# Light matrices folded during the attention rounds, the gating row kept in memory, routing scores two per round

**Profiler page.** One profiled execution on the slowest core, in us unless ns is written; L12 is line 12 of the kernel. 1 busy time (PEld: TensorE's weight loads), 2 busy tenths in 40 slices (PEclk: granted clock), 3 DMA queues, 4 the chain that ended last, 5 costly groups with the idle time before them and its releaser, 6 DMA issues.

```text
span 890.3 us, 15249 instructions; the slowest of 8 cores (883.2 to 890.3 us)
## 1 busy us (share of the span) xinstructions
PE 747.4 (84%) x4600; PEld 372.2 (42%) x4674; DVE 504.6 (57%) x1362; ACT 418.3 (47%) x802; POOL 85.5 (10%) x140
## 2 busy tenths in 40 slices
PE   0755858899999999999568988679999999999995
PEld 0732434454555555544233333234444444444442
DVE  3337748778777788999868898886410201000010
ACT  1132246777878887777655566445134200233000
POOL 7021000001000000000101111101220001000001
PEclk9998889999999999999979899899999999999998
DMA  8999996227999800000512555443899412200113
GB/s 155 173 158 179 233 232 163 96 82 136 106 107 108 109 1 13 25 25 25 179 36 114 200 221 212 156 189 143 195 207 162 99 24 28 44 1 1 24 24 47
DMA packets 39729, 98.59 MB, mean 111 GB/s; under 512 B 5473, under 2 KB 5729, under 8 KB 39650
## 3 DMA queue, kind: packets, MB, share of 16 engines
q0 software_dynamic: 23328, 52.70, 37.9%
q1 hardware_dynamic: 16130, 44.90, 13.9%
q10 hardware_dynamic: 192, 0.02, 0.0%
HBM read 104.14 MB, written 39.85 MB: 162 GB/s over the span
## 4 chain that ended last, share of the span: by engine, by line
PE 61%; issue 10%; another core or an unknown queue 9%; DVE 9%; ACT 4%; DMA 4%; SPq 1%; DVEq 1%; ACTq 0%; POOLq 0%
PE pX L1414 6%; PE pCR L1414 6%; PE pVA L1233 5%; PE pVB L1235 5%; PE pCR L1277 5%; PE pX L1277 5%; DMA x<-x_in 4%; PE pVB L1430 3%; PE pCB L1430 3%; PE pCA L1429 3%; PE pVA L1429 3%; ACT ob L532 3%; PE pX L1351 2%; PE pT L1339 1%
## 5 line engine op out<-in xcount | busy, mean ns | idle before, releaser
L1235 PE MATMUL pVB<-WVb,hT 128*128 128x512 bf16 x256 | 98.6, 385 | 0.7 <-issue 0.6
L1233 PE MATMUL pVA<-WVb,hT 128*128 128x512 bf16 x252 | 97.1, 385 | 0.3 <-DVE big L1018 0.3
L1277 PE MATMUL pX<-OWb,ob 128*128 128x512 bf16 x256 | 64.3, 391 | 10.0 <-DVE OWb L916 8.4
L1170 DVE TENSOR_TENSOR h<-pVA,Rb 128x512 f32<-128x512 f32 x4 | 2.8, 692 | 108.9 <-PE pVB L1432 108.9
L1277 PE MATMUL pCR<-OWb,ob 128*128 128x512 bf16 x256 | 61.6, 384 | 0.0
L1414 PE MATMUL pX<-OWb,x 128*128 128x512 bf16 x253 | 60.3, 379 | 0.2
L1414 PE MATMUL pCR<-OWb,x 128*128 128x512 bf16 x249 | 59.8, 379 | 0.4
L661 ACT ACTIVATE WVb<-pX,hcol 128x512 bf16<-128x512 f32 x16 | 11.0, 688 | 89.8 <-PE pX L1414 89.8
L532 ACT ACTIVATE ob<-pX,bvF 128x128 bf16<-128x128 f32 x128 | 36.5, 368 | 25.9 <-PE pX L1261 25.9
L1277 PEld LDWEIGHTS pX<-OWb,ob 128*128 128x128 bf16 x256 | 25.1, 99 | 44.0 <-issue 16.3
L624 ACT COPY OWb<-pT 128x1024 bf16<-128x1024 bf16 x32 | 32.3, 1010 | 20.8 <-PE pT L1339 17.9
(11 more groups left out here) (338 smaller groups left out, 1787.7 us busy)
## 6 DMA issues: line engine op xcount, KB each, us to landing
x<-x_in SPq DMA_DIRECT2D x32, 512.0 KB, 10.8
y<-x SPq DMA_DIRECT2D x32, 512.0 KB, 3.6
x<-wmod POOLq DMA_DIRECT2D x24, 512.0 KB, 50.4
d_hw<-hw POOLq DMA_DIRECT2D x4, 2048.0 KB, 52.8
x<-d_hw POOLq DMA_DIRECT2D x4, 2048.0 KB, 11.3
x<-hw POOLq DMA_DIRECT2D x4, 2048.0 KB, 37.5
d_h<-ob SPq DMA_DIRECT2D x20, 256.0 KB, 2.1
WVb<-WV POOLq DMA_DIRECT2D x4, 512.0 KB, 41.3
```

Source lines behind the costliest of these rows:

```text
L1233: e.matmul(T["pVA"], T["hT"][:, j * 128:(j + 1) * 128], T["WVb"][:, j * 1024: j * 1024 + 512], start=(j == 0), stop=(j == 7))
L1235: m = e.matmul(T["pVB"], T["hT"][:, j * 128:(j + 1) * 128], T["WVb"][:, j * 1024 + 512: (j + 1) * 1024], start=(j == 0), stop=(j == 7))
L1277: m = e.matmul(T[bank], T["outT"][:, j * 128:(j + 1) * 128], T["OWb"][:, j * 1024 + half * 512: j * 1024 + half * 512 + 512], start=(j == ...
```

**Starting point.**

- time, median of 3 (lowest to highest): 891.04 us (891.03 to 892.4)
- profiled execution: 891.82 us, span of its slowest core 890.3 us
- spans of the eight cores: 883.2 to 890.3 us
- busy: TensorE matmul, VectorE, ScalarE: 747.4, 504.6, 418.3 us (84, 57, 47%)
- chain that ended last: PE 61%, issue 10%, DVE 9%, ACT 4%, DMA 4%

**Computes.**

```python
mod = (silu(c) @ wmod).reshape(8, 6, 1, -1)
sa, ca, ga, sb, cb, gb = (mod[:, i] for i in range(6))
ga, gb = [(2 * (g >= 0) - 1) * maximum(abs(g), 0.25) for g in (ga, gb)]
h = layernorm(x) * (1 + ca) + sa
x = x + ga * attn(h)       # exp gates, cumulative sums over the tokens, values, output projection
h = layernorm(x) * (1 + cb) + sb
x = x + gb * ffn(h)        # below

def feed_forward(x, gamma, w1, b1, w2, b2):
    return gelu(rms_norm(x, gamma) @ w1 + b1) @ w2 + b2
light_out = feed_forward(x, light...)              # all tokens, hidden width 512
s = einsum('bnd,d->bn', x, routing_token)
scores = coor_descent(s, k=1152, n_iters=50)       # iterative scaling of the scores
sel_scores, sel_idx = top_k(scores, 1024)
heavy_out = zeros.at[sel_idx].set(feed_forward(x[sel_idx], heavy...))   # hidden width 4096
ffn = light_out + heavy_out
```

**Change tried.** The light matrices are loaded (and cast) straight into the space of x chunks 28 to 31 after round 8, folded by VectorE in rounds 11 to 15, stored to memory with the folded bias and the gating row, and loaded back around the transition. Chunks 27 to 31 load after that store, and the casts of the heavy matrix start without waiting for the x loads. Row sums and squares of chunks 12 to 15 move a round or more later; the scores of chunks 0 to 6 are spread over rounds 5 to 8; the gating row is made in four quarters. The first four light transposes get four banks and stand ahead of the last output projection; VectorE copies the fourth. The second normalisation of the first eight chunks starts a round earlier. The DMAs of the routing's operand move from ScalarE's queue to SyncE's; 27 routing steps instead of 36 stand ahead of the first light addition.

```diff
-PRE_AT = 23
+PRE_AT = 22
+    T["lwb"] = xv(11264, 4096).bitcast(BF16)          # space of x chunks 28 to 31
-    T["hl"] = (T["hbf"], T["hT"], T["outT"], T["outbf"])
+    T["hl"] = (T["hbf"], T["hT"], T["cvt"], T["outbf"])
+    T["ltp"] = (T["pT"], T["pTOT"].bitcast(BF16), T["pVA"].bitcast(BF16), T["pVB"].bitcast(BF16))
 # SyncE
     e.wait_ge(S["mod_mm"], 6)
+    load_x(NEARLY + 8)
     e.wait_ge(S["folded"], 8)
-    for c in range(NEARLY + 8, NCH - 1):
-        load_x(c)
-    e.wait_ge(S["gbb"], 2)
-    load_x(NCH - 1)
+    load_x(NEARLY + 9)
+    e.wait_ge(S["gbb"], 1)
+    e.dma_start(T["lb2f"], T["lb2"]).then_inc(S["lb2"], 16)
+    e.wait_ge(S["lwf"], 13)
+    e.dma_start(T["d_lw"], T["lwb"]).then_inc(S["lst"], 16)
+    e.dma_start(T["d_lb"], T["lbb"]).then_inc(S["lst"], 16)
+    e.dma_start(T["d_gb"], T["h2x"]).then_inc(S["lst"], 16)
+    e.wait_ge(S["lst"], 48)
+    for c in range(NEARLY + 10, NCH):
+        load_x(c)
...
+    e.wait_ge(S["es"], 1)
+    for q in range(4):
+        e.dma_start(T["es32"][:, q * 32:(q + 1) * 32], T["es"][q * 32:(q + 1) * 32, :]).then_inc(S["es32"], 16)
+    e.wait_ge(S["s1"], NCH)
+    e.dma_start(T["GBb2"], T["d_gb"]).then_inc(S["gbl"], 16)
 # GpSimd
-    for k in range(NXS):
-        e.wait_ge(S["x", k], 16 * (NCH // NXS))
+    e.wait_ge(S["mod_mm"], 6)
+    e.dma_start(T["lwb"][:, 0:4096]..., T["lw1"]...).then_inc(S["lw1"], 16)
+    e.dma_start(T["lwb"][:, 4096:8192]..., T["lw2"]...).then_inc(S["lw2"], 16)
     for p in range(4):
         e.dma_start(T["d_hw1"][...], T["hw1"][...], max_dma_last_dim=CAST_RUN).then_inc(S["cast1"], 16)
-    e.dma_start(T["d_lw1"], T["lw1"], max_dma_last_dim=CAST_RUN).then_inc(S["cast2"], 16)
-    e.dma_start(T["d_lw2"], T["lw2"], max_dma_last_dim=CAST_RUN).then_inc(S["cast2"], 16)
...
     e.wait_ge(S["vals"], NCH)
-    e.wait_ge(S["cast2"], 32)
+    e.wait_ge(S["lst"], 48)
+    e.dma_start(T["v_lw1b"], T["d_lw"][:, 0:4096]).then_inc(S["lw1"], 16)
...
+    e.wait_ge(S["rl1"], 16)
+    e.dma_start(T["v_lw2b"], T["d_lw"][:, 4096:8192]).then_inc(S["lw2"], 16)
 # ScalarE, in round c
+        for n in SQUARES_AT[c]:
+            row_squares(n, sum(map(len, SUMS_AT[:c])))
+        for n in SUMS_AT[c]:
+            row_sum(n, sum(map(len, SQUARES_AT[:c + 1])))
         if late:
             second_var(c - 3)
-        if NBN <= c + 8 < NCH:
-            row_squares(c + 8)
-        if NBN <= c + 9 < NCH:
-            row_sum(c + 9)
 # ScalarE, at the transition
     second_var(NCH - 2)
+    for c in range(3):
+        stage_h(c)
     second_var(NCH - 1)
     second_rstd(1)
-    e.activation(T["GBb2"], T["h2x"], AF.Copy, scale=2.0).then_inc(S["gb_ev"], 1)
     e.activation(T["es"], T["tF"], AF.Exp).then_inc(S["es"], 1)
-    e.wait_ge(S["es"], 1)
-    for q in range(4):
-        e.dma_start(T["es32"][...], T["es"][...]).then_inc(S["es32"], 16)
...
-    for c in range(4):
-        stage_h(c)
 # where the work is placed
+SCORE_AT = [[] for _ in range(NCH)]
+for _n in range(NCH - 2):
+    SCORE_AT[max(_n + 2, MOD_AT + 2 + (_n + 1) // 2)].append(_n)
+SUMS_AT = [[], [], [], [], [12], [13], [14, 15]] + [[c + 9] if c + 9 < NCH else [] for c in range(7, NCH)]
+SQUARES_AT = [[], [], [], [], [], [12], [13], [14, 15]] + [[c + 8] if c + 8 < NCH else [] for c in range(8, NCH)]
+GAIN_AT = {8: (0, 1), 9: (2,), 10: (3,)}
+FOLD_AT = 11
-PRE_POPS = 36
+PRE_POPS = 27
-HEAVY_AT = 27
+HEAVY_AT = DIG_SLOT + 13
 # VectorE
+    def fold_first(s):
+        ...
+        w = T["lwb"][:, s * 512:(s + 1) * 512]
+        e.tensor_scalar(w, w, T["lgc"][:, s:s + 1], None, ALU.mult).then_inc(S["lwf"], 1)
+    def fold_second(s):
+        ...
+        w = T["lwb"][:, 4096 + s * 1024: 4096 + (s + 1) * 1024]
+        e.scalar_tensor_tensor(w, w, 2.0, T["h2x"], ALU.mult, ALU.mult).then_inc(S["lwf"], 1)
...
+        if FOLD_AT <= c < FOLD_AT + 4:
+            fold_second(c - FOLD_AT)
+        if c == FOLD_AT + 4:
+            fold_bias()
         weighted(c)
...
-        while c >= MOD_AT + 2 and scored <= c - 2:
-            score(scored)
-            scored += 1
+        for n in SCORE_AT[c]:
+            score(n)
         if c >= 1:
             residual_a(c - 1)
+        if FOLD_AT <= c < FOLD_AT + 4:
+            fold_first(2 * (c - FOLD_AT))
+            fold_first(2 * (c - FOLD_AT) + 1)
...
     second_mean(NCH - 1)
+    e.wait_ge(S["l_tp"], 4)
+    e.wait_ge(S["o_b"], NCH)
+    e.tensor_copy(T["hTg"][0]..., T["ltp"][3]...).then_inc(S["l_hT"], 1)
     score(NCH - 1)
...
-    for s in range(8):
-        w = T["v_lw1b"][:, s * 512:(s + 1) * 512]
-        e.tensor_scalar(w, w, T["lgc"][:, s:s + 1], None, ALU.mult).then_inc(S["lwf"], 1)
-    e.tensor_tensor(T["lb2gb"], T["lb2f"], T["GBb2"][0:1, 0:1024], ALU.mult).then_inc(S["lb2g"], 1)
-    for s in range(4):
-        w = T["v_lw2b"][:, s * 1024:(s + 1) * 1024]
-        e.tensor_tensor(w, w, T["GBb2"], ALU.mult).then_inc(S["lwf"], 1)
     second_scale(NPRE + 1)
     second_shift(NPRE + 1)
     pop(PRE_POPS)
 # TensorE
     heads_turn(NCH - 1)
-    out_project(NCH - 1)
...
     for n in range(4):
         light_transpose(n)
+    out_project(NCH - 1)
     light_w1(0, 0)
```

More of the change, by code:

```diff
@@ L64 @@
     "dve", "act",
-    "gb_ev", "lb2g", "lwf", "es_in", "es", "es32", "rt_v", "rt_t", "rt_own", "rt_hot", "rt_list", "cast1", "cast2",
+    "gbl", "lst", "lwf", "es_in", "es", "es32", "rt_v", "rt_t", "rt_own", "rt_hot", "rt_list", "cast1",
     "l_tp", "l_hT", "l_w1", "l_gel", "l_w2", "l_xo",
@@ L125, in _declare @@
     d("d_h", [N, D], BF16, kind="Internal")
-    d("d_lw1", [D, DL], BF16, kind="Internal")
-    d("d_lw2", [DL, D], BF16, kind="Internal")
+    d("d_lw", [128, 8192], BF16, kind="Internal")
+    d("d_lb", [1, D], BF16, kind="Internal")
+    d("d_gb", [128, D], kind="Internal")
     d("d_hw1", [D, DH], BF16, kind="Internal")
@@ L169, in _declare @@
     T["wq"] = tuple(xv(1024 * k, 1024).bitcast(BF16) for k in range(8))
[L170 to L182, removed]
+    T["wmb"] = {"ga": xv(11264, 4096).bitcast(BF16), "cb": xv(0, 4096).bitcast(BF16),
+                "sb": xv(4096, 4096).bitcast(BF16), "gb": xv(11264, 4096).bitcast(BF16)}
+    T["lwb"] = xv(11264, 4096).bitcast(BF16)
+    T["csb"] = xv(8192, 512).bitcast(BF16)
+    T["v_rr"] = xv(8704, 128)
+    T["v_ncr"] = xv(8832, 32)
+    T["trigp"] = xv(8864, 40)
+    T["cvec"] = xv(8904, 8)
+    T["csil"] = xv(8912, 4).bitcast(BF16)
+    T["modF"] = xv(8920, 16)
+    T["modFb"] = xv(8936, 4).bitcast(BF16)
+    T["v_GAb"] = xv(9216, 1024)
+    T["v_gm"] = xv(10240, 1024)[:, 0:512]
+    T["v_gs"] = xv(10240, 1024)[:, 512:1024]
+    T["lbb"] = T["v_gm"].bitcast(BF16)[0:1, :]
     T["argr"] = T["h2x"]
@@ L187, in _declare @@
     T["rtb"] = T["h2"]
-    T["lb2gb"] = T["cvt"][0:1, :]
+    T["lb2gb"] = T["outT"][0:1, :]
     T["hb2b"] = T["h2x"].bitcast(BF16)[0:1, 0:1024]
@@ L192, in _declare @@
     T["jkD"], T["jkA"], T["jkB"] = bigh[:, 2048:3072], T["outbf"], bigh[:, 3072:4096]
-    T["lb2f"] = T["big1"][0:1, 1024:2048]
+    T["lb2f"] = T["h2"][0:1, :]
     T["h2t"] = (T["h2"], T["h2x"])
@@ L298, in sp_program @@
         load_x(c)
+    e.dma_start(T["hcol"], T["lghgF"]).then_inc(S["rt_lg"], 16)
     e.wait_ge(S["mod_mm"], 6)
+    load_x(NEARLY + 8)
     e.wait_ge(S["folded"], 8)
-    for c in range(NEARLY + 8, NCH - 1):
+    load_x(NEARLY + 9)
[7 more added lines that the diff above has]
+    for c in range(NEARLY + 10, NCH):
         load_x(c)
-    e.wait_ge(S["gbb"], 2)
-    load_x(NCH - 1)
-    e.dma_start(T["hcol"], T["lghgF"]).then_inc(S["rt_lg"], 16)
     def spill(n):
@@ L311, in reload @@
         if n < 4:
-            done, count = (("hn_tp", NCH), ("vals", NCH), ("o_b", NCH), (f"sp{(NPRE - 1) % 4}", 16 * ((NPRE - 1) // 4 + 1)))[n]
+            done, count = (("hn_tp", NCH), ("vals", NCH), ("cum", NCH), (f"sp{(NPRE - 1) % 4}", 16 * ((NPRE - 1) // 4 + 1)))[n]
             e.wait_ge(S[done], count)
@@ L317, in reload @@
         e.dma_start(T["hl"][n % 4], T["d_h"][n * 128:(n + 1) * 128, :]).then_inc(S[f"rl{n % 4}"], 16)
-    for n in range(NPRE):
+    for n in range(NPRE - 1):
         spill(n)
-    for n in range(4):
+    reload(0)
+    reload(1)
+    spill(NPRE - 1)
+    reload(3)
+    reload(2)
+    for n in range(4, NPRE):
         reload(n)
-    e.wait_ge(S["s1"], NCH)
-    e.wait_ge(S["sq2"], NCH)
-    e.dma_start(T["lb2f"], T["lb2"]).then_inc(S["lb2"], 16)
+    e.wait_ge(S["o_b"], NCH)
+    e.dma_start(T["lb2gb"], T["d_lb"]).then_inc(S["lb2"], 16)
+    e.wait_ge(S["kk_d"], NCH)
     e.dma_start(T["lists"], T["c_lists"]).then_inc(S["jsh"], 16)
     e.dma_start(T["jsh"], T["c_jsh"]).then_inc(S["jsh"], 16)
-    for n in range(4, NPRE):
-        reload(n)
+    e.wait_ge(S["es"], 1)
[3 more added lines that the diff above has]
+    e.dma_start(T["GBb2"], T["d_gb"]).then_inc(S["gbl"], 16)
     for c in range(NCH):
@@ L372, in pool_program @@
     load_mod("gb", 5)
-    for k in range(NXS):
-        e.wait_ge(S["x", k], 16 * (NCH // NXS))
+    e.wait_ge(S["mod_mm"], 6)
```

(128 more changed lines are left out.)

**Estimate beforehand.** The slowest link of TensorE's chain was taken to set the pace in the attention rounds. From 891 us, 12 (early rounds) and 7.5 (transition) came off and 2.5 (late transfers, VectorE work) went on: 874 us, range 865 to 884.

**Effect.** The edit cost 0.87% of the run time.

| | before | after |
|---|---|---|
| median of 5 runs (lowest to highest) | 891.76 us (891.03 to 892.4) | 897.85 us (896.58 to 904.75) |
| ratio to before, 95% interval | | 1.0087 [1.0062, 1.0111] |
| span of the core that is read here (core 4) | 890.3 us | 897.4 us |
| spans of the eight cores | 883.2 to 890.3 us | 882.1 to 903.2 us |

A forecast was written before the change was run, and what follows sets the result against it.

The forecast's parts named there:

- the first light matmul no longer waits for a chain of copies and should start some 10 us sooner: Transition: folds leave VectorE, so the first light matmul starts some 10 us sooner; part of the transition's 7.5 us.
- as forecast (9): Transition: the first light addition was estimated to come 9 us before its earlier 467.40 us.
- The early rounds, "Sum: 12 us": Rounds 3 to 8: about 8 us from chunk 12's later row sum, 5 from moved scores, 1 given away in round 8.
- The light matrices may miss round 11 and chunk 27 its row sum: Rounds 11 to 18: extra VectorE work and transfers meeting busy DMA engines; 2.5 us lost on both.
- The routing steps behind the first addition, 1.5 us: Light rounds: nine routing steps move behind the first addition, one more slow round for a fast one; 1.5 us back.
- The strongest way to slower: Saturated DMA engines: folds wait 8 us, chunk 27 comes 15 us late, wmod's rows eat the early gain; 897 us, slower 0.04.

**Why the prediction was wrong.**

The forecast was 874 us, faster with chance 0.93. The kernel became 0.87% slower [0.62, 1.11], some 24 us from the forecast.

- **The step that failed, and the main cause of the outcome: "the first light matmul no longer waits for a chain of copies and should start some 10 us sooner".** It took the four transposes, put ahead of the last output projection, as free of waits. The third needs chunk 2 back from memory. On core 4 its reload was issued 9.7 us behind the gates of round 31, after a spill and another reload, and landed when TensorE had been idle for 5.18 us (4.6 to 8.4 us over the eight cores); the projection stood behind it in program order and started 19.0 us behind those gates instead of the 11.5 us of before, at the lower clock. So the first light matmul came 3 us sooner behind round 31 and not 10. With the projection alone put back ahead of the transposes the ratio fell from 1.0087 to 0.9974: 10 us, more than the whole loss. In that run the first light addition did come 10 us sooner behind round 31 (36.3 against 46.3 us), as forecast (9). So the mechanism of the gain was right, and one operand of the reordered work, which the diff shows as a reload with waits of its own, was not followed to its landing.
- **Not in the sum at all: the heavy transposes**, which make the operand of the heavy layer's first matmuls. The diff moves them one light round later, to the last four rounds. The first heavy matmul then waits 2.2 to 2.6 us for the last copy on every core, where it had waited for nothing, and on the three of the eight cores where the clock falls in that wait the first eight matmuls take 3.0 to 3.5 us instead of 1.89. With the projection put back, putting the heavy transposes back as well took another 0.5%, 4 us, off the time.
- **The early rounds, "Sum: 12 us": mis-sized.** The row sums and the early scores alone, moved in the kernel before, gave 5.9 us (ratio 0.9934). The rows came from the core that chunk 12 had reached last: ScalarE waited 11.1 us there, 4.3 to 8.6 us on the other seven. On that core the gates of round 10 came 10.0 us sooner in that run, on the others 4.7 to 9.8 us. A gain on the worst core of one execution is not that of the kernel. And the scores were not what TensorE waited for in round 5: with three of the four gone the round became 3.4 us shorter, not 5, its wait stayed (2.67 us), and rounds 7 and 8 gave back 1.8 us, not 1.
- **"The light matrices may miss round 11 and chunk 27 its row sum", 2.5 us for both: mis-sized.** From the gates of round 10 to those of round 31 it took 2.8 to 10.8 us more than before on the six cores that did not run at a lower clock from 150 to 300 us. The light matrices came in time. The prediction has 1.3 us of VectorE work in each of rounds 11 to 14; its rows (2.19 and 4.61 us, over four rounds) give 1.7, and measured are 1.9. Still, these rounds became no more than 0.5 us longer each, and from the gates of round 10 to those of 18 it is 2.8 to 3.0 us in all, of which 0.9 us in round 10, ahead of the folds. The rest is chunk 27, which was waited for up to 7.5 us: the 2.6 MB of stores took 26 us beside the casts, 9 us without them. The Trainium skill says in "DMA: Bandwidth & Descriptors", section "Queues, rings and completion order", that each DMA engine goes round robin between the queues it has work for, packet by packet. The trace agrees as far as it goes: the stores took nearly three times as long with the casts' queue full, and the DMA share was 1.02 to 1.11 meanwhile. Putting the casts behind the x loads alone left the ratio at 1.0067, since they then met the spills of round 24.
- **The routing steps behind the first addition, 1.5 us: right in kind.** From first to last light addition it is 181.9 us before and 184.3 after on core 4, and 179.0 to 179.7 before against 181.3 to 181.5 after on most of the others: about 2 us. No run had the old number of steps in the new kernel, so that these steps are the cause is likely and not shown.
- The strongest way to slower was named as chunk 27 and the folds being late. Chunk 27 was late, but that was not what made the kernel slower: with the reordering and the heavy transposes undone and the casts left, chunk 27 was still waited for 1.8 to 5.8 us and the kernel took 0.9928 of before.

With the projection and the heavy transposes put back, and the casts behind the x loads, the kernel takes 0.9922 of before, 7 us less. That it isn't the 17 us less of the forecast is in the main the 6 us that the early rounds gave too little, and what the attention rounds from 10 on lose. No run has the folds alone.

**What to carry to other kernels.**

Before a piece of work is moved ahead of another on an in-order engine, follow each of its operands to the moment it lands: one late reload in front of a projection on the path cost 10 us, as much as the reordered transition had to give. Transfers freed from a wait go somewhere: ask what else needs the DMA engines in every stretch they can reach. And read a wait on all cores before it is priced; one core's 11 us was the others' 4 to 9.

**What the runs showed of the hardware.**

A wait in front of a run of matmuls can cost more than itself, and need not. Behind the 4.6 to 8.4 us for chunk 2 the first eight matmuls of 512 columns took up to 3.62 us instead of 1.89, and longer than 1.89 on every core. Behind the 2.2 to 2.6 us at the start of the heavy layer they took 3.0 to 3.5 us on three cores and 1.89 on five, in one execution; on core 4 the granted clock was 0.71 from 655 to 660 us. In the runs without these two waits all eight cores had 1.89 us in both places.

Stores of 2.6 MB took 26 us with a queue of casts in flight and 9 us without.

The cores of one execution, with the same program, differed by 0 to 7.5 us in the wait for the same chunk (two of the eight ran at a lower clock then, and did not wait). A late chunk spreads the cores, but it is not the only thing that does: the gates of round 31 lay within 3.3 us of each other where only the early rounds had been changed, within 6.5 us where the projection had been put back and chunk 27 was late, and within 7.0 us where the casts came behind the x loads and no row sum waited.
